# Six-stage kernel: the expert stages' routing steps, transposes and event order placed anew

**Profiler page.** The page is one execution under the profiler, slowest core; times in us unless marked ns, Lnnn a source line. Parts: engine busy times, 40 slices in busy tenths (PEclk is TensorE's granted clock), DMA queues, the critical chain, the costliest instruction groups (busy, mean ns, idle before and its releaser), DMA issues.

```text
span 1293.9 us, 18688 instructions
## 1 busy us (share of the span) xinstructions
PE 1030.7 (80%) x5218; PEld 775.8 (60%) x5218; DVE 882.2 (68%) x2410; ACT 509.1 (39%) x1097; POOL 458.7 (35%) x502
## 2 busy tenths in 40 slices
PE   1448763838878989899989996759989979999995
PEld 1325532515567878766666664438878856657664
DVE  5778948578969898756366535868888856546633
ACT  2224363214335555633333223425555553242330
POOL 3514551303657777700000004746777740000000
PEclk9757976657979999999999997979999989999998
DMA  6000000000000000000000000000000000000002
GB/s 201 0 1 1 0 1 0 1 0 0 1 0 2 0 0 1 1 1 1 1 1 1 1 1 1 0 0 1 1 0 0 1 1 1 1 1 1 1 1 65
DMA packets 6316, 9.33 MB, mean 7 GB/s; under 512 B 624, under 2 KB 4720, under 8 KB 6000
## 3 DMA queue, kind: packets, MB, share of 16 engines
q1 hardware_dynamic: 6256, 8.58, 2.1%
HBM read 6.48 MB, written 2.10 MB: 7 GB/s over the span
## 4 chain that ended last, share of the span: by engine, by line
PE 25%; issue 22%; DVE 4%; POOL 3%; ACT 2%; POOLq 0%; DVEq 0%; ACTq 0%
PE PS L733 8%; PE PS L862 5%; PE PS L828 4%; PE PS L792 1%; PE PS L854 1%; PE PS L816 1%; PE PS L817 1%; DVE acc L1620 1%; PE PS L715 1%; POOL X L507 1%; POOL xn L504 1%; POOL xn L501 1%; PE PS L837 1%; DVE gate_s L1592 0%; ACT prod L1128 0%
## 5 line engine op out<-in xcount | busy, mean ns | idle before, releaser
L1128 ACT ACTIVATE prod<-PS,gate_s 128x192 f32<-128x192 f32 x512 | 185.4, 417 | 141.5 <-PE PS L733 105.6
L733 PE MATMUL PS<-wqkv_h,xt_h 128*128 128x384 f32 x512 | 186.7, 365 | 29.8 <-ACT prod L1128 19.2
L733 PE MATMUL PS<-wqkv_h,xt_l 128*128 128x384 f32 x512 | 173.8, 339 | 0.0
L733 PE MATMUL PS<-wqkv_l,xt_h 128*128 128x384 f32 x512 | 173.7, 339 | 0.0
L1167 ACT ACTIVATE p_t<-PS 128x512 f32<-128x512 f32 (+3 forms) x160 | 83.7, 532 | 223.3 <-PE PS L819 132.7
L463 POOL TENSOR_TENSOR prod<-prod 128x384 f32<-128x384 f32 x128 | 129.5, 1012 | 81.3 <-ACT prod L1128 76.3
L1620 DVE SCALAR_TENSOR_TENSOR acc<-PS,gate_s,acc 128x192 f32<-128x192 f32 x384 | 140.2, 408 | 17.0 <-PE PS L733 14.2
L862 PEld LDWEIGHTS PS<-late,mx_s 128*128 128x128 f32 x1024 | 135.8, 197 | 25.2 <-issue 18.0
L828 PE MATMUL PS<-p_t,qkv 128*65 128x512 f32 (+3 forms) x320 | 146.1, 540 | 0.0
L1691 DVE TENSOR_TENSOR mx_s<-PS,att_t 128x512 f32<-128x512 f32 x128 | 86.7, 687 | 81.2 <-PE PS L854 69.5
L862 PE MATMUL PS<-late,mx_s 128*128 128x128 f32 x1024 | 139.5, 281 | 2.5 <-DVE X L1699 2.5
(11 more groups left out here) (263 smaller groups left out, 2012.9 us busy)
## 6 DMA issues: line engine op xcount, KB each, us to landing
out_dram<-X SPq DMA_DIRECT2D x1, 2048.0 KB, 8.7
raw<-wqkv_dram SPq DMA_DIRECT2D x1, 1536.0 KB, 6.7
late<-late_dram SPq DMA_DIRECT2D x1, 1088.0 KB, 8.8
raw<-split_dram SPq DMA_DIRECT2D x1, 896.0 KB, 9.3
early<-early_dram SPq DMA_DIRECT2D x1, 745.5 KB, 4.8
w_gx<-w_in_dram SPq DMA_DIRECT2D x8, 1.0 KB, 4.2
w_ga<-w_a_dram SPq DMA_DIRECT2D x8, 1.0 KB, 2.5
X<-x_dram SPq DMA_DIRECT2D x2, 0.5 KB, 9.5
```

What stands on the lines that cost most here:

```text
L733: last = nc.tensor.matmul(bank(4 + g % RING)[:, 0:2 * QKV], x_part[:, par, tok], w_part[:, cols], start=(m == 0), stop=(m == 2))
L1128: nc.scalar.activation(prod[:, t % 2, 2 * m + h, :], bank(4 + g % RING)[:, h * QKV:(h + 1) * QKV], ACT.Copy, scale=gate_s[:, par, t, e:e + ...
```

**Old kernel.**

| what | before |
|---|---|
| median of three | 1,295.74 us |
| profiled execution: its time, its span | 1,295.94 us, 1,293.9 us |
| TensorE busy in the span | 1,030.7 us (80%) |
| VectorE busy | 882.2 us (68%) |
| ScalarE busy | 509.1 us (39%) |
| GpSimd busy | 458.7 us (35%) |
| first part, from its first to its last projection | from 369.7 us in the first stage to 1,046.4 us in the second |
| attention, first to last `pv` | from 554.0 us in the first stage to 1,267.2 us in the second |

**Computes.**

```python
def _L1_ffn_ref(hidden_states, sim_matrix, gates, q_proj, k_proj, v_proj, o_proj):
    rw = _gating(hidden_states, sim_matrix, gates)      # 16 weights per token, softmax over the active experts
    q = jnp.einsum('bte,bted->btd', rw, jnp.einsum('btc,ecd->bted', hidden_states, q_proj))
    k = jnp.einsum('bte,bted->btd', rw, jnp.einsum('btc,ecd->bted', hidden_states, k_proj))
    v = jnp.einsum('bte,bted->btd', rw, jnp.einsum('btc,ecd->bted', hidden_states, v_proj))
    scores = jnp.einsum('bqd,bkd->bqk', q, k) * scale
    scores = jnp.where(causal, scores, -jnp.inf)
    attn = jnp.einsum('bqk,bkd->bqd', jax.nn.softmax(scores, axis=-1), v)
    mixed = attn[:, :, None, :] * rw[..., None]
    return jnp.einsum('bted,edc->btc', mixed, o_proj)
```

**Modification.** The routing steps of the next chunk take the places 3 to 13 instead of 4 to 15; for that the logits are computed in the middle of a chunk's first tile instead of behind it. The transposes of queries and keys go into one of the two banks of the maxima instead of a shared one. The constants that place the streams in `ORDER` are changed: outputs from 1.1 instead of 4.5, transposes and maxima a little later, VectorE's share of the transposes 3.9 instead of 2.7 behind them.

```diff
-OUT_FROM = 4.5
-PREP_AT = 0.8
-PREP_ROW_END = 10.7
-LOW_FROM = 2.7
-MAX_FROM = 5.0
-MAX_UNTIL = 4.5
-NM_FROM = 3.0
+OUT_FROM = 1.1
+PREP_AT = 1.2
+PREP_ROW_END = 12.7
+LOW_FROM = 3.9
+ADD_LATER = 4
+MAX_FROM = 5.6
+MAX_UNTIL = 5.5
+NM_FROM = 2.3
...
-        at = order.index(("og", c, E // 2 - 1)) + 4
+        at = order.index(("og", c, E // 2 - 1)) + (ADD_LATER if c + 1 < CHUNKS else 1)
...
-SHARED = [e for e in ORDER if e[0] in ("prep", "nm", "sum", "rw", "bc")]
+SHARED = [e for e in ORDER if e[0] in ("nm", "sum", "rw", "bc")]
...
+def prep_bank(c):
+    return 2 + (PLACE["max", c, 0] + 1) % 2
...
-                def project(c, par, t):
+                def project(c, par, t, between=None):
...
                     for g in range(E // 2):
+                        if g == 5 and between:
+                            between(c + 1, 1 - par)
...
-                    project(c, par, 0)
-                    if ahead:
-                        logits(c + 1, 1 - par)
+                    project(c, par, 0, logits if ahead else None)
...
                 def prep(c, n):
-                    shared_left(("prep", c, n))
+                    if c:
+                        pe.wait_ge(sem("max_read", s), nth(s, ("max", c, 0)) - 1)
                     pe.wait_ge(sem("qkv_done", s), after(N0 + CT * (c + 1) - 1))
                     for t in range(CT):
-                        last = nc.tensor.transpose(bank(shared_bank(("prep", c, n)))[:, t * P:(t + 1) * P], qkv[:, CT * c + t, 0:2 * HD], ident[:, :])
+                        last = nc.tensor.transpose(bank(prep_bank(c))[:, t * P:(t + 1) * P], qkv[:, CT * c + t, 0:2 * HD], ident[:, :])
...
+                ROUTE_PLACES = (3, 4, 5, 6, 7, 8, 9, 10, 11, 12, 12, 13)
...
-                            if t > 0:
-                                for step in range(ROUTE_STEPS):
-                                    if step * (CT - 1) * groups // ROUTE_STEPS == (t - 1) * groups + m:
-                                        route(c + 1, 1 - par, step)
+                            for step, place in enumerate(ROUTE_PLACES):
+                                if place == groups * t + m:
+                                    route(c + 1, 1 - par, step)
```

More of the change, by code:

```diff
@@ L760, in shared_left @@
                     before = shared_before(event)
-                    if before[0] == "prep":
-                        pe.wait_ge(sem("prep_hi", s), PARTS * nth(s, before))
-                        pe.wait_ge(sem("prep_lo", s), LOWS * nth(s, before))
                     if before[0] == "nm":
@@ L1133, in prep @@
                     act.wait_ge(sem("qkt_done", s), nth(s, ("prep", c, n)))
-                    both = bank(shared_bank(("prep", c, n)))
+                    both = bank(prep_bank(c))
                     cols = slice((c % PER_ROW) * CHUNK, (c % PER_ROW + 1) * CHUNK)
```

**Effect.** New time over old: 1.0075, so slower.

The changed kernel takes 1,306.93 us, median of 14 executions (1,297.74 to 1,312.72), where the kernel before takes 1,296.02 us (14 executions, 1,294.17 to 1,302.13). The ratio is 1.0075, 95% interval 1.0054 to 1.0096: slower by 0.75%, outside the range of the prediction. The profiled execution took 1,308.44 us, its span 1,306.5 us, 12.6 us more than the span before.

The account below looks back on a forecast made before the run. The prediction took TensorE and VectorE as nearly level in the first part and TensorE as the bound in the second; 10 + 7 + 2 less 4 gave 15 us off 1,295.7, about 1,281 us, range 1,264 to 1,298.

Parts of the forecast that it names:

- 10 us won in the first part: Expert stages' first part: earlier gates win 10 of the 19.2 us that TensorE waited for ScalarE, mostly at chunk boundaries.
- 4 us for new waits: Whole kernel: an allowance of 4 us for new waits, taken off the predicted gains.
- No engine gets less to do: Whole kernel: same matmuls, products and routing steps in another order; only TensorE's idle time in the expert stages can be won.
- 7 and 2 us: Second part: 7 us from the spread's 10.8 us wait behind transposes, 2 from the scores' 13.7 us behind exponentials.
- The stretch that the prediction read: Second part: profile window with TensorE busy 28.77 of 30 us, read as TensorE being the bound.
- The reason to discount the gain: Second part: outputs at a chunk's start need attention ScalarE is just copying; scores' wait shrinks only some 2 us.
- The strongest way to the other side: Outputs behind the last values wait some 2 us in each of 14 chunks: 1,305 us; chance of slower 0.10.

**Why the prediction was wrong: the first part.**

The kernel became 0.75% slower, 1,306.9 us for 1,296.0, because moving the routing steps and the logits forward in the first part of each expert stage (the projections) cost 34.7 us in the traces, more than the 22.9 us that the new order in the rest won. Of the 34.7 us, 20.5 are the same matmuls taking longer on TensorE while its granted clock was lower, and 14.2 are new idle time. With the routing steps and the logits put back, and all else as changed, the kernel took 1,275.0 us, 1.8% less than before, and the first part its old 173.8 us a stage. The prediction had 10 us won in the first part, 4 us for new waits in the whole kernel, and nothing for the clock; these three fail.

A place, below, is the gap behind one of VectorE's 16 pairs of experts in a chunk (512 tokens, some 22 us); a routing step in a place holds VectorE back from its next pair, and so from freeing that pair's PSUM bank.

1. *"No engine gets less to do", the same work in another order.* Right as far as instructions go, but not for their time. VectorE's 448 instructions of a first part took 155.4 us for 148.2. Some small routing operations last as long as the GpSimd sum that they meet: one of 64 elements a partition took 0.21 us in the old place and 1.04 us in the new one, beside a GpSimd sum of 0.99 us, and its mean went from 271 to 884 ns with the new place. The Trainium skill says on "SBUF — State Buffer", section "Who interferes with whom", that a VectorE instruction with two SBUF inputs contends with a GpSimd instruction that reads SBUF; the 1.04 us beside the 0.99 us agree. No run took GpSimd's sum away to test it.

2. *The gates lie ready earlier, so 10 us of the 19.2 us that TensorE waited for ScalarE, mostly at the chunk's boundary, are won.* This step failed. The place of the wait was read rightly: six waits a stage of 1.1 to 1.2 us in the first tile of a chunk. And the wait did go, on ScalarE from 35.9 us for the gates to 3.9, on TensorE from 19.2 us for ScalarE to 4.8. But nothing came of it. Even in the best form of it tried, with one routing step to a place and each one place earlier, a chunk at full clock took 21.9 us, just as before: TensorE's waits for ScalarE fell from 9.5 to 2.1 us a stage, and its waits for VectorE's sums rose from 5.2 to 14.6. The wait only changed its releaser.

3. *4 us for new waits.* This term was mis-sized. Two routing steps share place 12 and the last stands in place 13, so VectorE comes late to the bank that TensorE needs for the chunk's last pair, and TensorE pauses 2.1 us; its waits for VectorE's sums grew from 5.2 to some 19 us a stage. With the steps in places of their own the kernel took 1,284.4 us, where the kernel before took 1,298.0 on the same chip, and the longest such wait was 1.1 us. The logits in the middle of the first tile are a second fault of their own: with the routing put back alone, TensorE waited 0.57 us a chunk ahead of them, the clock fell behind them in every such chunk, a chunk took 23.9 us, and the kernel 1,301.6 us, where the kernel before took 1,298.0.

4. *TensorE's clock was not in the sum.* The granted clock of the first part fell from 0.99 to 0.90 and 0.93 in the two stages. Behind the 2.1 us pause it drops to 0.50, 1.2 GHz for 2.4, for some 3 us in most chunks, and once in each stage for 10 to 14 us: matmuls of 0.34 us took 0.52. With ten unused matmuls put into the pause the clock held from the second chunk on, and the kernel took 1,296.1 us, where the kernel before took 1,298.0 on the same chip: the two first parts were 14.6 us shorter than in the changed kernel. The Trainium skill describes the like on "TensorE: Matmul & The Clock Gate", section "A second HAM failure mode: psum-queue depth-cycling": frequent short idle times between groups of matmuls that cycle through PSUM banks make the clock swing between its levels. The traces here agree: it swung between 1.0 and 0.50 in most chunks, while the projections cycled through four banks.

5. *The second part, where transposes leave the shared bank and outputs begin with the chunk: 7 and 2 us.* Right in mechanism, too small. The wait behind the transposes, 10.8 us, went wholly; the scores' wait for the exponentials fell from 13.7 us to 2.8. The rest of the kernel became 22.9 us shorter. The stretch that the prediction read, TensorE busy 28.77 of 30 us, held less idle time than the part as a whole, 22.0 of 237.2 us in the first stage. The reason to discount the gain, outputs waiting for the attention that ScalarE is just copying, showed as 0.4 us a stage at most: TensorE's wait for VectorE's multiplication ahead of the spreads went from 1.6 to 2.0 us.

6. *The strongest way to the other side* was outputs waiting behind the last values, some 2 us a chunk, at 1,305 us. The time came out there by chance: that wait is the 0.4 us a stage of the point before, and the loss lies in the other part.

What stays open: which of the 1.1 us a chunk that remain with a full clock is VectorE's longer work and which the later order; how the loss from the logits in mid-tile divides between the wait ahead of them and the clock; and why a filled pause did not hold the clock there. Routing steps one to a place with the logits put back behind the first tile were not run.

**What to carry to other kernels.**

Where two engines are nearly level, look not at the longest wait but at what each engine does in the place to which work is moved: two steps in one slot of a ring of buffers make a pause, even if their sum is unchanged, and a wait that goes may come back behind the other engine. Price a pause of TensorE with what the clock takes behind it, and read the granted clock by stage. Time the parts of a change apart: here one part was worth -1.8%, and two others took it back and more.

**What the runs showed of the hardware that was not expected.**

- A TensorE that did 70 matmuls more a stage, all in a pause, made the kernel faster by the comparison with the changed one: ratio to before 0.998 for 1.0075.
- In most chunks of the changed kernel the clock fell behind a single pause of 2.1 us. In the kernel before it did not fall behind pauses of 1.2 us followed by four pairs of projections. It did fall where twelve matmuls of 16 columns, 0.11 us apart, stood with a wait of 0.6 us ahead of them, even with the earlier pause filled; the same twelve behind a full tile of projections left it at 1.0. With one routing step to a place, those twelve in mid-tile went with a fall in the first chunk of each stage and in three of the twelve chunks behind.
- A VectorE operation of 64 elements a partition with two SBUF inputs, 0.21 us at its shortest, ended within 0.1 us of the GpSimd sum that it met: it took 1.04 us beside a sum of 0.99 us that began 0.04 us earlier, 0.63 beside one of 0.59, and 0.50 where it began 0.58 us into one of 1.00.
- The changed kernel's executions spread from 1,297.7 us (mean granted clock 0.887) to 1,312.7 us (0.874): on the whole the slower ones had the lower clock.
